# A two-sweep graph and expert layer: the first sweep starts from five node blocks, its side work is dealt anew, and two weight splits move to the second sweep

### What is the reference?

```python
def _L0_gnn_ref(x, weight, row, col, vals):      # row = src, col = dst, vals = edge_weight
    h = jnp.einsum('nf,ef->ne', x, weight)       # 2048 x 512
    msgs = vals[:, None] * h[col]                # 32768 edges
    return jax.ops.segment_sum(msgs, row, num_segments=2048)
...
def _L0_ffn_ref(x, Wg, bg, W1, b1, W2, b2):      # 8 experts, 512 -> 64 -> 512, top 2
    gate_scores = jax.nn.softmax(xt @ Wg + bg, axis=-1)
    topk_scores, topk_idx = jax.lax.top_k(gate_scores, 2)
    topk_scores = topk_scores / jnp.sum(topk_scores, axis=-1, keepdims=True)
    combine = jnp.sum(jax.nn.one_hot(topk_idx, 8) * topk_scores[..., None], axis=1)
    h = jax.nn.gelu(jnp.einsum('td,edf->etf', xt, W1) + b1[:, None, :], approximate=False)
    expert_out = jnp.einsum('etf,efd->etd', h, W2) + b2[:, None, :]
    return jnp.einsum('te,etd->td', combine, expert_out)
...
x = x + _L0_gnn_ref(_layernorm(x), L0_gnn_weight, src, dst, edge_weight)
x = x + _L0_ffn_ref(_layernorm(x)[None], Wg, bg, W1, b1, W2, b2)[0]
```

### What was edited?

`EARLY` goes from 6 to 5 and the cuts between the parts move with it. Nodes 0 to 4 stay between the sort batches of ONE; three more come before the first sweep, eight come in it, two in each of its first two units and then one a unit. The last of five normalisations goes from GpSimd to VectorE. The dense steps start at unit 7 instead of 5 and come by two and three in turn. The low halves of the weight of h are made between the ranks; the edge loads are issued by SyncE. The splits of w1 and w2 move behind the first sweep, and PE waits for them at their first use.

```diff
-CT = (60, 84, 112)
-C0 = (0, 60, 144)
+CT = (60, 80, 116)
+C0 = (0, 60, 140)
-EARLY = 6
+EARLY = 5
-SIZES = {ONE: (3,) * 7, HOT: (3,) * 5, TWO: (3,) * 8 + (2, 2)}
+SIZES = {ONE: (3,) * 6 + (2,), HOT: (3,) * 5, TWO: (3,) * 9 + (2,)}
...
+NODES0 = EARLY + 3
+STATISTICS = ((6, 7), (8,), (9, 10), (11,), (12, 13), (14,), (15,)) + ((),) * 9
+HOT_FROM = 7
 def nodes_in(u):
-    return range(NODES0 + 2 * u, min(NODES0 + 2 * u + 2, NB))
+    def done(v):
+        return min(NODES0 + v + min(v, 2), NB)
+    return range(done(u), done(u + 1))
 def batches_in(u):
     def done(v):
-        return len(SIZES[ONE]) + min((v + 1) * 5 // 4, len(BATCH) - len(SIZES[ONE]))
-    return range(done(u - 1), done(u))
+        return len(SIZES[ONE]) + min(v * 6 // 5, len(BATCH) - len(SIZES[ONE]))
+    return range(done(u), done(u + 1))
 def steps_in(u):
-    return range(min(max(0, u - 5) * 2, STEPS), min(max(0, u - 4) * 2, STEPS))
-NODES0 = len(SIZES[ONE]) + 2
+    def done(v):
+        return min(max(0, (v - HOT_FROM) * 5 // 2), STEPS)
+    return range(done(u), done(u + 1))
...
@@ sync: the edge loads, before on ScalarE's queue
                 if q == 1:
+                    for c in SORTED:
+                        sp.dma_start(dst_i[:, part_cols(c)], run_of(dst, c)).then_inc(s_edge, 16)
+                        sp.dma_start(w_in[:, part_cols(c)], run_of(w, c)).then_inc(s_edge, 16)
@@ gpsimd
-            for q in range(1, len(GROUPS)):
+            for q in range(1, len(GROUPS) - 1):
                 normalise(q)
@@ scalar
-                if i + 9 < NB:
-                    statistics(i + 9)
+                for b in STATISTICS[i]:
+                    statistics(b)
...
-            for b in range(4):
+            for b in range(5):
                 statistics(b)
             rows_of(0)
             rows_of(1)
-            statistics(4)
...
+            statistics(5)
             transposed_hi(0)
-            for b in range(5, 9):
-                statistics(b)
-            for i in range(len(SIZES[ONE])):
+            for i in range(EARLY):
                 node(i)
             copy_part(ONE)
...
-                if u == NB - 2:
+                if u == NB - 1:
                     split_hi(s_small, 96, gws[:, 0, :, :], gw_in[:, :, :])
                     split_hi(s_small, 96, b2s[:, :], b2_in[:, :])
-                    split_hi(s_w1, 16 * KD, w1s[:, 0, :, :], w1_in)
-                    split_hi(s_w2, 16, w2s[:, 0, :, :], w2_in)
             a.wait_ge(ratio_made, 1)
             for sub in range(2):
                 times_ratio(NB, sub)
+            split_hi(s_w1, 16 * KD, w1s[:, 0, :, :], w1_in)
...
+                if p == 0:
+                    split_hi(s_w2, 16, w2s[:, 0, :, :], w2_in)
@@ vector
-                if i > 0:
+                if i > 0 and i != EARLY:
                     h_low(i - 1)
...
             for i in range(len(SIZES[ONE])):
                 places(i)
-                node(i)
+                if i < EARLY:
+                    node(i)
+                if i == EARLY:
+                    h_low(EARLY - 1)
...
-            for i in range(len(SIZES[ONE]), NODES0):
+            for i in range(EARLY, NODES0):
                 node(i)
+            normalise(len(GROUPS) - 1)
...
-                if u == 5:
+                if u == HOT_FROM:
                     v.wait_ge(part_copied, 2)
                     all_stored(v)
...
-                    split_low(3, w1s[:, 1, :, :], w1_in, w1s[:, 0, :, :])
-                    split_low(4, w2s[:, 1, :, :], w2_in, w2s[:, 0, :, :])
...
+                if p == 0:
+                    split_low(3, w1s[:, 1, :, :], w1_in, w1s[:, 0, :, :])
+                    split_low(4, w2s[:, 1, :, :], w2_in, w2s[:, 0, :, :])
@@ tensor
             for i in range(len(SIZES[ONE])):
-                node(i)
+                if i < EARLY:
+                    node(i)
                 move(i)
+            node(EARLY)
...
-            for i in range(len(SIZES[ONE]), NODES0):
+            for i in range(EARLY + 1, NODES0):
                 node(i)
...
-                if u == 6:
+                if u == HOT_FROM + 1:
                     pe.wait_ge(h_split, NB)
...
-            pe.wait_ge(adj_split, NB // TI)
...
-            pe.wait_ge(weights_split, 4)
...
+                wait(pe, adj_split, 3 if b == 0 else 4)    # in hot_messages
...
+                    pe.wait_ge(weights_split, 3)           # before the gate product
...
+                    pe.wait_ge(weights_split, 4)           # before the last expert product
```

More of the change, by code:

```diff
@@ L139, in gnn_moe @@
         iota_m = sb("iota_m", [P, P, GT[TWO]], F16)
-        first_q = sb("first_q", [P, CT[TWO]], F32)
+        first_q = sb("first_q", [P, -(-CT[TWO] // NB) * NB], F32)
         iota8 = sb("iota8", [P, NE], F32)
@@ L258, in gnn_moe @@
             sem("ranks_summed"), sem("unfit_made"), sem("unfit_summed"), sem("spill_known"))
+        local_known = sem("local_known")
         wgT_moved, wgT_hi, wgT_split = sem("wgT_moved"), sem("wgT_hi"), sem("wgT_split")
@@ L412, in _ @@
                                             base=0, pattern=[[-1, P]], channel_multiplier=1))
-            own(nc.gpsimd.iota(first_q[:, :], pattern=[[NB, CT[TWO] // 16], [0, 16]], base=-NB,
+            own(nc.gpsimd.iota(first_q[:, :], pattern=[[NB, -(-CT[TWO] // NB)], [0, NB]], base=-NB,
                                channel_multiplier=0, allow_small_or_imprecise_dtypes=True))
@@ L554, in split_hi @@
                 nc.scalar.activation(hi, whole, ACT.Copy, scale=SC_M).then_inc(weights_hi, 1)
-            for c in SORTED:
-                a.dma_start(dst_i[:, part_cols(c)], run_of(dst, c)).then_inc(s_edge, 16)
-                a.dma_start(w_in[:, part_cols(c)], run_of(w, c)).then_inc(s_edge, 16)
-            for b in range(4):
+            for b in range(5):
                 statistics(b)
@@ L647, in rsqrt_newton, with normalise @@
                     own(nc.vector.scalar_tensor_tensor(y, t, 1.5, y, ALU.add, ALU.mult))
+            def normalise(q):
+                i, j = GROUPS[q]
+                v.wait_ge(squares_made, j)
+                own(nc.vector.tensor_scalar(var[:, i:j], squares[:, i:j], 1.0 / D, EPS, ALU.mult, ALU.add))
+                y, xv, t = rstd[:, i:j], var[:, i:j], newton[:, i:j]
+                nc.vector.tensor_scalar(y.bitcast(I32), xv.bitcast(I32), -0.5, MAGIC, ALU.mult, ALU.add)
+                own(nc.vector.tensor_scalar(xv, xv, -0.5, None, ALU.mult))
+                for _ in range(3):
+                    own(nc.vector.tensor_tensor(t, y, y, ALU.mult))
+                    own(nc.vector.tensor_tensor(t, t, xv, ALU.mult))
+                    own(nc.vector.scalar_tensor_tensor(y, t, 1.5, y, ALU.add, ALU.mult))
+                v.wait_ge(rstd_made, q)
+                nc.vector.tensor_tensor(shift[:, i:j], neg_mean[:, i:j], rstd[:, i:j], ALU.mult).then_inc(rstd_made, 1)
             def by_four(tile):
@@ L678, in _ @@
                                         ALU.mult).then_inc(prefix_made, 1)
[L680 to L684, removed]
+            nc.vector.tensor_scalar(local_i[:, :], src_i[:, :], P - 1, None, ALU.bitwise_and).then_inc(local_known, 1)
             def pick(i):
@@ L694, in _ @@
                 pick(i)
[L695 to L698, removed]
+                if i == 4:
                     v.wait_ge(consts_made, 2)
+                    v.wait_ge(local_known, 1)
+                    v.wait_ge(s_edge, 96)
+                    nc.vector.tensor_scalar(field[:, :, 2, :], by_four(w_in[:, :]), SC_W, None, ALU.mult)
+                    nc.vector.tensor_copy(field[:, :, 1, :], by_four(local_i[:, :]))
+                    nc.vector.tensor_copy(field[:, :, 0, :], by_four(dst_i[:, :]))
                     for c in PARTS:
@@ L707, in _ @@
                     own(nc.vector.tensor_tensor(from_q[:, 0:C0[TWO]], from_q[:, 0:C0[TWO]], excluded[:, :], ALU.add))
+                    nc.vector.scalar_tensor_tensor(field[:, :, 3, :], by_four(w_in[:, :]), SC_W, field[:, :, 2, :],
+                                                   ALU.mult, ALU.subtract)
+                    for k in range(KD):
+                        v.wait_ge(wgT_hi, k + 1)
+                        nc.vector.scalar_tensor_tensor(wgT[:, 1, k, :], bank[WG_BANK[k]][:, :], SC_M, wgT[:, 0, k, :],
+                                                       ALU.mult, ALU.subtract).then_inc(wgT_split, 1)
             v.wait_ge(ranks_summed, len(PARTS))
@@ L715, in _ @@
             own(nc.vector.tensor_copy(slot[:, 0, :], slot_i[:, 0, :]))
[L716 to L719, removed]
             def transposed_low(t):
@@ L1038, in _ @@
             sum_ranks(ONE)
-            for i in range(5, len(CHUNKS)):
+            for i in range(5, 7):
                 sum_chunk(i)
             sum_ranks(HOT)
-            sum_ranks(TWO)
+            for i in range(7, len(CHUNKS)):
+                sum_chunk(i)
             pe.wait_ge(wgT_split, KD)
             transpose_node(0)
+            sum_ranks(TWO)
```

### Where does the old version spend its time?

How to read it: one execution, slowest core, us unless ns; L and a number is a source line. 1 busy time by engine, 2 the same in 40 slices (tenths; PEclk the granted TensorE clock), 3 DMA queues, 4 the chain that set the end, 5 groups by cost and what they waited for, 6 DMA issues and landing times.

```text
span 466.4 us, 7684 instructions
## 1 busy us (share of the span) xinstructions
PE 382.0 (82%) x2714; PEld 248.0 (53%) x2714; DVE 322.5 (69%) x850; ACT 259.7 (56%) x613; POOL 268.4 (58%) x327
## 2 busy tenths in 40 slices
PE   3858994899989997796365689988888998888885
PEld 3535662455555663553133456665655666565562
DVE  4867867166867958666475778877776887777672
ACT  4649763132104574485945877576657657665531
POOL 4823517777777877747787776675655666510000
PEclk9979998799998997989768999889899988989999
DMA  8700114687776666697646677655655665530001
GB/s 251 241 1 23 69 47 126 206 251 248 236 249 194 176 189 180 195 263 226 195 141 197 178 216 217 186 166 161 182 166 166 196 182 165 159 106 24 23 24 46
DMA packets 32454, 75.42 MB, mean 162 GB/s; under 512 B 10888, under 2 KB 10888, under 8 KB 32416
## 3 DMA queue, kind: packets, MB, share of 16 engines
q0 software_dynamic: 17920, 58.73, 43.8%
q1 hardware_dynamic: 13632, 15.93, 10.0%
q10 hardware_dynamic: 864, 0.26, 0.2%
HBM read 66.53 MB, written 8.39 MB: 161 GB/s over the span
## 4 chain that ended last, share of the span: by engine, by line
PE 29%; ACT 13%; DVE 8%; issue 2%; DVEq 0%
PE bank L990 19%; ACT ratio_rows L531 8%; PE bank L1100 7%; DVE xnT L927 2%; PE bank L1158 2%; ACT xnT L610 2%; DVE rows L815 2%; DVE acc L935 1%; DVE sharedT L953 1%; ACT sharedT L542 1%; DVE w1s L843 0%; ACT result L542 0%; DVE w2s L843 0%; ACT wg_in L633 0%; ACT w2s L554 0%
## 5 line engine op out<-in xcount | busy, mean ns | idle before, releaser
L441 POOL DMA_INDIRECT rows<-h_dram,at_i x224 | 236.6, 1056 | 100.9 <-issue 65.5
L1100 PE MATMUL bank<-rows,wsel 128*128 128x512 f16 x448 | 125.0, 402 | 13.2 <-DMA rows<-h_dram,at_i 7.0
L1100 PEld LDWEIGHTS bank<-rows,wsel 128*128 128x128 f16 x448 | 60.1, 138 | 55.9 <-issue 22.4
L531 ACT ACTIVATE ratio_rows<-rows,ratio 128x512 f16<-128x512 f16 x128 | 81.4, 708 | 2.4 <-DVE rows L815 2.4
L990 PE MATMUL bank<-xnT,w1s 128*128 128x128 f16 x768 | 58.4, 250 | 0.0
L990 PEld LDWEIGHTS bank<-xnT,w1s 128*128 128x128 f16 x768 | 56.0, 115 | 0.0
L1059 PE MATMUL bank<-sort_tiles 128*128 128x192 f16 (+1 forms) x256 | 45.1, 341 | 6.7 <-DVE sort_tiles L754 6.7
L542 ACT ACTIVATE result<-result,hot_f 128x128 f16<-128x128 f16 x80 | 25.3, 400 | 41.3 <-DVE result L828 41.3
L990 PE MATMUL bank<-wgT,xnT 128*128 128x512 f16 x192 | 45.4, 387 | 0.7 <-DVE xnT L723 0.6
L990 PE MATMUL bank<-w2s,sharedT 128*128 128x512 f16 x192 | 44.1, 379 | 2.0 <-DVE sharedT L953 1.1
L1059 PEld LDWEIGHTS bank<-sort_tiles 128*128 128x128 f16 x256 | 29.1, 117 | 19.8 <-DVE sort_tiles L754 8.5
(11 more groups left out here) (164 smaller groups left out, 590.3 us busy)
## 6 DMA issues: line engine op xcount, KB each, us to landing
out_dram<-result SPq DMA_DIRECT2D x16, 256.0 KB, 3.8
rows<-h_dram,at_i POOLq DMA_INDIRECT x224, 3.7
acc<-in_x_dram SPq DMA_DIRECT2D x3, 1024.0 KB, 12.7
h_dram<-result SPq DMA_DIRECT2D x8, 256.0 KB, 3.8
h_dram<-sharedT SPq DMA_DIRECT2D x7, 256.0 KB, 3.7
acc<-in_x_dram SPq DMA_DIRECT2D x2, 512.0 KB, 5.5
wg_in<-in_L_gnn_weight_dram SPq DMA_DIRECT2D x1, 1024.0 KB, 8.8
sort_tiles<-in_L_ffn_W_dram SPq DMA_DIRECT2D x4, 256.0 KB, 6.0
```

Source lines behind the costliest of these rows:

```text
L441: g.indirect_dma_start(row_tile(n, t), None, h_dram[0:EARLY * P if c == ONE else N, :], bass.IndirectOffsetOnAxis(ap=at_i[c][:, b, t:t + 1 ...
L531: last = nc.scalar.activation(ratio_rows[:, k % 2, t, :], row_tile(n, sub * TI + t)[:, 0:D], ACT.Copy, scale=ratio[c][:, b, sub * TI + t:s ...
L1100: last = nc.tensor.matmul(out_ap, left, right, start=(first and t == 0 and i == 0), stop=(t == m - 1 and i == len(terms) - 1))
```

### How fast was the old version?

| | |
|---|---|
| time, median of 3 | 466.59 us (466.36 to 468.81) |
| the profiled execution | 468.52 us, span 466.4 us |
| PE busy | 382.0 us (82%) |
| DVE busy | 322.5 us (69%) |
| ACT busy | 259.7 us (56%) |
| POOL busy | 268.4 us (58%) |
| DMA | 75.42 MB, mean 162 GB/s |
| first gather issued | 74.07 us |
| first product of the second sweep | 236.73 us |

### What was predicted before the run?

It took PE as the first sweep's limit and the second sweep's steps, about 13.5 us per block, as unchanged. Terms -9 - 1.5 - 3 - 2 were summed to about -16 to -17: 450 us, range 443 to 458.

### Faster or slower?

Slower: a run takes 0.68% more time than it did.

The kernel after takes 469.68 us (median of 20 runs, 467.92 to 471.35), the kernel before 466.51 us on the same terms; the ratio is 1.0068 with an interval of 1.005 to 1.0085. The profiled execution has a span of 467.9 us against 466.4.

What follows compares the result with a forecast made beforehand.

Steps and rivals of the forecast that it cites:

- The first gather starts about 9 us earlier: Ahead of the first sweep: slots at about 64 us and the last normalisation on VectorE let the gather start 9 us earlier.
- the second term: At the start: moving the weight transposes' low halves into VectorE's waits may give another 1 to 2 us, summed as -1.5.
- the first term: Ahead of the first sweep: two nodes fewer between the sort batches and nothing holding the gather, summed as -9.
- The 2.9 us for a round without a node: Between the sort batches: a round without a node takes about 2.9 us, one with a node 5.1 us.
- PE's idle 7.0 us before the first messages: Before the first sweep's messages: PE's idle 7.0 us goes, as nodes 5 to 7 fill that time.
- In the first sweep PE is the limit, and an even deal should close some holes, net -3 us: First sweep: PE takes one more node; about 13 us of idling, of which 6 are given back; net -3.
- 5 us saved between the sweeps, 3 given back: PE's 10.08 us wait between sweeps shrinks, saving 5 us; splits before the second sweep's first expert products cost 3; net -2.
- The way to the other side: Three dense steps in one unit stretch the first sweep's end; w1 and w2 add 8.35 us: about 470 us; slower 0.02.

### Why was the prediction wrong?

The forecast was 450 us, about 16 us faster; measured were 469.68 us against 466.51, 0.7% slower. The main cause: the change deals the 20 dense steps that build the adjacency matrix as two and three a unit (the work of the first sweep for one target block) instead of two, while their operands still have two buffers. In a unit with three, VectorE fills both buffers and then stands before the third until PE has done all messages of the next unit and the first dense step; only behind that come the next selection and the next sort batch, so PE in turn waits for VectorE and ScalarE. VectorE waited 18.3 us there in all, before not at all, and units 9 to 15 of the first sweep went from 8.2 us to 10.7 us each. With a third buffer and nothing else changed the kernel took 456.34 us, 2.1% faster than before; with two dense steps a unit it took 459.79 us; and the late deal alone, put on the old kernel, made that one slower, 476.46 us.

In the two profiled executions the difference adds up. The kernel after led by 12.7 us at the addition of block 8, lost 17.8 us up to that of block 15, won 8.9 us between the sweeps and gave 5.3 back behind them: 1.5 us more, 467.9 against 466.4.

Point by point:

- "The first gather starts about 9 us earlier": right, and nearly in size. It went from 74.07 to 60.38 us, 13.7 us, and the first block was added up 12.1 us earlier. The sum had 9 for two fewer nodes among the sort batches and a gather that nothing holds, and 1.5 for work moved into VectorE's waits at the start. The first sort batch of part ONE began at 26.88 instead of 31.02 us, so the second term was 4.1: the low halves of the weight, 2.48 us, were out of the way, and the first transposed block, for which VectorE had waited 1.84 us, was there. From that batch to the slots it took 32.3 us instead of 38.5, and from the slots to the gather 1.2 instead of 4.6, so the first term was 9.6. The 2.9 us for a round without a node, said to be read from the rows of the trace, stands in none of them: both rows of the sort there are of rounds with a node. PE's idle 7.0 us before the first messages went as forecast; they started at 70.34 us instead of 82.85.
- "In the first sweep PE is the limit, and an even deal should close some holes, net -3 us": this is the step that failed. It held PE's own work for the limit of the stretch, added that up and gave back idle time, as if the order between the engines were free. It is not: the dense steps pass from VectorE over ScalarE to PE through two buffers, and PE takes them one unit later. With two a unit, every step found its buffer free (VectorE never waited for one); with three, the third could not, and VectorE stood 5.4, 6.5, 3.8 and 2.3 us in the four units that have three. Instead of -3 us the stretch cost 17.8 us between the additions of blocks 8 and 15. With the third buffer the same seven units took 60.7 us against 57.1 before, 3.7 us more. They have 18 dense steps instead of 14 and five sort batches instead of four; but with two dense steps a unit, 14 as before, they took 61.2 us, so what makes the rest stays open.
- The new deal of the sort batches is part of the same "even deal". With the old deal of the batches put back alone the kernel took 464.79 us, ratio 0.9956 against 1.0068, about 5 us less. Its trace has none of that in the first sweep (the second began 0.5 us later), but shorter blocks in the second. What the deal itself costs stays open. Undone alone, either it or the missing buffer takes away more than the whole 3.2 us that the kernel after is slower, but the buffer is the larger, 13 us, and the one that the trace shows as a wait.
- PE's granted clock made it worse, and the forecast had no term for it. Behind a third step PE stood 2.69 us for its weights and 1.28 us for the sort batch; the granted clock was then 0.50 in that batch and in the first 3.6 us of the messages, where two products took 1.06 us, and 0.99 behind that, where they took 0.59. One such place, behind a stop of 3.46 us, is in the kernel before as well. The Trainium skill, page "TensorE: Matmul & The Clock Gate", section "Part 1: The HAM clock gate", says the gate passes half or all of the pulses, 1.2 or 2.4 GHz, by how busy PE has been. The trace agrees, with half the clock behind the stops and all of it later. The mean granted clock of the stretch from block 8 to block 15 fell from 0.91 to 0.84; with the third buffer it was 0.94, and PE was busy 51.36 us there instead of 55.90.
- "5 us saved between the sweeps, 3 given back", net 2: right in direction, both too small. The gap fell by 8.9 us, 5.3 came back in the second sweep, and 3.6 stayed. With the splits put back ahead of the second sweep's work on ScalarE and VectorE the kernel took 472.91 us, ratio 1.0147 against 1.0068, which is 3.7 us.
- The terms -9, -1.5, -3 and -2 add up to -15.5, which gives 451 us from 466.6, and not to -16 or -17. That changes nothing in the outcome.
- The way to the other side was given as 470 us, which is the time that came, but for the wrong reason in half, and so partly by luck: it named three dense steps in one unit, and added that the splits in the second sweep would cost 8 us. The first was the cause, as a matter of buffers and not of load; the move of the splits was a gain. The chances of 0.03 for the same time and 0.02 for slower were far too small: the change put a new number, three, beside an old one, two, and both stood in the code.

The Trainium skill, page "Perfetto Trace Analysis", section "Optimization Strategy", takes a gap that repeats on the engine that should be saturated as a possible sign of too few buffers. Here it repeats on VectorE, in the units with three steps, and PE's gaps behind it are named after other tiles. The third buffer shows that the sign was true.

### What carries over to other kernels?

When a schedule deals side work to the steps of a loop, count for each ring of buffers how many items one step now produces before the consumer's turn comes, and compare that with the ring. If the consumer takes them one step later, a step may produce no more than the ring holds; the average per step does not matter. And an earlier start of a pipeline is worth only as much as the narrowest stage behind it lets through: look for the next bound before counting the lead as a gain.

### What did the runs show of the hardware?

A block of the second sweep takes 12.8 us or 14.0 us in the same kernel, with the same instructions. Stretches of the kernel with the third buffer, and then of the kernel before (busy us of PE, PEld, DVE, ACT and POOL, then granted clock, DMA share, GB/s):

```profile
324.50:337.30 12.80, 10.94 (x105) 7.45 (x102) 10.35 (x34) 8.89 (x19) 8.26 (x9) 1.00 0.66 183
337.30:350.20 12.90, 11.05 (x106) 7.58 (x104) 10.39 (x37) 8.88 (x19) 8.35 (x9) 1.00 0.67 188
```

```profile
390.00:404.00 14.00, 12.39 (x112) 9.08 (x111) 10.43 (x34) 8.88 (x19) 8.23 (x9) 0.92 0.60 170
404.00:416.80 12.80, 10.95 (x100) 7.47 (x98) 10.33 (x34) 8.88 (x19) 5.18 (x6) 0.98 0.52 157
416.80:430.80 14.00, 12.39 (x100) 9.08 (x99) 10.35 (x36) 8.84 (x19) 0.00 (x0) 0.87 0.05 20
```

DVE and ACT are busy for the same time in both kinds; PE is busy 1.4 us longer in the 14.0 us blocks, with a granted clock of 0.87 to 0.92, between the levels of 1.2 and 2.4 GHz, so part of the block is at 1.2. That a long block comes with more of the low clock is shown; which of the two brings the other is not. In the profiled executions of the kernels before and after one short block follows two long ones for most of the sweep; that of the third-buffer kernel had five short ones in a row, and is at 452.81 us the fastest of its five, whose median is 456.34. So several microseconds of a single trace of this kernel can come from that alone, and the readings above rest on the ratios and on the part up to block 3 of the second sweep. VectorE's addition for that block comes at 282.12 us in the kernel after and at 270.07 with the third buffer, 12.1 us earlier, where the ratios give 13:

```profile
270.07 0.69 DVE L959 SCALAR_TENSOR_TENSOR acc<-bank,acc 128x512 f32<-128x512 f32 x1
```
